# Second pass of an attention and expert block: x2 turned by VectorE by way of DRAM, with new orders on all engines

**Trace summary.** How to read it: one execution, slowest core, us unless ns; L and a number is a source line. 1 busy time by engine, 2 the same in 40 slices (tenths; PEclk the granted TensorE clock), 3 DMA queues, 4 the chain that set the end, 5 groups by cost and what they waited for, 6 DMA issues and landing times.

```text
span 1215.1 us, 18365 instructions
## 1 busy us (share of the span) xinstructions
PE 1202.4 (99%) x5680; PEld 987.7 (81%) x5680; DVE 1001.0 (82%) x2218; ACT 545.0 (45%) x1127; POOL 609.1 (50%) x458
## 2 busy tenths in 40 slices
PE   8999999999999999999999999999999999999998
PEld 5888878787877787887778888888888888888887
DVE  6988788988889888886788888888887888888775
ACT  4455454454454545454534343443434343443432
POOL 1443433333333443444556575766657576675741
PEclk9999999999999999999999999999999999999999
DMA  6565544444343343443231322313232231322201
GB/s 225 166 192 180 159 129 143 139 138 125 111 131 107 119 129 120 124 139 112 79 96 61 96 77 81 104 53 104 63 95 88 70 105 53 105 70 88 87 19 53
DMA packets 128515, 131.65 MB, mean 108 GB/s; under 512 B 12233, under 2 KB 82289, under 8 KB 128417
## 3 DMA queue, kind: packets, MB, share of 16 engines
q1 hardware_dynamic: 128416, 130.47, 34.6%
HBM read 80.62 MB, written 49.81 MB: 107 GB/s over the span
## 4 chain that ended last, share of the span: by engine, by line
PE 85%; DVE 5%; issue 4%; ACT 3%; DMA 1%; POOL 1%; SPq 0%; POOLq 0%; DVEq 0%; ACTq 0%
PE ps L1637 26%; PE ps L1638 26%; PE ps L1644 26%; PE ps L1853 3%; PE ps L1845 1%; DMA wm_in<-in_L_wmod_dram 1%; PE ps L1745 1%; DVE zk L1306 1%; DMA q_in<-q_scratch 1%; ACT exp_k L859 1%; ACT exp_q L830 1%; DVE qf L1282 1%; ACT exp_q L832 1%; POOL cn L725 1%; ACT exp_k L861 0%
## 5 line engine op out<-in xcount | busy, mean ns | idle before, releaser
L696 POOL TENSOR_TENSOR xn_lo<-xn,xn_hi 128x512 fp32r<-128x512 f32 x64 | 85.9, 1342 | 279.6 <-ACT xn_hi L821 279.6
L725 POOL TENSOR_TENSOR cn<-c,half 128x16 f32<-128x16 f32 x32 | 104.1, 3254 | 189.8 <-DVE c L1405 189.8
L830 ACT ACTIVATE exp_q<-qf 128x512 f32<-128x512 f32 x64 | 40.5, 632 | 150.5 <-DVE qf L1282 150.3
L1637 PE MATMUL ps<-wk_hi,xT_hi 128*128 128x512 f32 x256 | 101.8, 398 | 2.3 <-ACT xT_hi L815 2.3
L1637 PE MATMUL ps<-g_hi,qT_hi 128*128 128x512 f32 x256 | 103.2, 403 | 0.1
L1637 PE MATMUL ps<-v_hi,xT_hi 128*128 128x512 f32 x256 | 103.0, 402 | 0.0
L1637 PE MATMUL ps<-k_hi,xn_hi 128*128 128x512 f32 x256 | 102.7, 401 | 0.0
L1637 PE MATMUL ps<-wq_hi,xT_hi 128*128 128x512 f32 x256 | 102.5, 400 | 0.1
L1638 PE MATMUL ps<-wq_lo,xT_hi 128*128 128x512 f32 x256 | 101.4, 396 | 0.0
L1638 PE MATMUL ps<-wk_lo,xT_hi 128*128 128x512 f32 x256 | 101.3, 396 | 0.0
L1638 PE MATMUL ps<-k_lo,xn_hi 128*128 128x512 f32 x256 | 100.6, 393 | 0.0
(11 more groups left out here) (250 smaller groups left out, 3333.8 us busy)
## 6 DMA issues: line engine op xcount, KB each, us to landing
xin<-_attn_hidden_states_dram SPq DMA_DIRECT2D x64, 256.0 KB, 3.1
q_scratch<-qf SPq DMA_DIRECT2D x64, 256.0 KB, 3.3
xin<-_attn_hidden_states_dram SPq DMA_DIRECT2D x32, 512.0 KB, 4.2
q_in<-q_scratch SPq DMA_DIRECT2D x128, 128.0 KB, 2.9
out_dram<-qf SPq DMA_DIRECT2D x64, 256.0 KB, 2.0
xn_scratch<-xn SPq DMA_DIRECT2D x62, 256.0 KB, 2.0
xq<-xn_scratch SPq DMA_DIRECT2D x248, 64.0 KB, 2.5
wm_in<-in_L_wmod_dram SPq DMA_DIRECT2D x4, 1024.0 KB, 6.1
```

The costliest lines, as they stand in the source:

```text
L696: nc.gpsimd.tensor_tensor(moved(xn_lo[:, 1 - s, :], i + 1), kept(xn[:, 1 - s, :], i + 1), moved(f32(xn_hi[:, 1 - s, :]), i + 1), ALU.subtr ...
L725: nc.gpsimd.tensor_tensor(cn[:].rearrange("p h e -> p (h e)"), c2[:].rearrange("p h e -> p (h e)"), half[:], ALU.pow).then_inc(cn_done, 1)
L830: nc.scalar.activation(exp_q[:, s, :], zq[:, s, :], ACT.Relu, scale=-1.0).then_inc(rq_done, 1)
L1637: nc.tensor.matmul(dst, ah, bh, start=start and n == 0, stop=False)
```

**Old kernel.**

- median of 3 runs: 1216.73 us (1216.63 to 1216.82)
- profiled execution: 1216.84 us, span 1215.1 us, clock 1.0
- TensorE busy: 1202.4 us (99%)
- VectorE busy: 1001.0 us (82%)
- ScalarE busy: 545.0 us (45%)
- GpSimd busy: 609.1 us (50%)
- chain that ended last, by engine: PE 85%, DVE 5%, issue 4%, ACT 3%, DMA 1%, POOL 1%
- DMA: 131.65 MB, mean 108 GB/s

**Computes.**

```python
def reference(...):
    x = L0_attn_hidden_states                                   # (1, 8192, 512) f32
    mod = (silu(L0_c) @ L0_wmod).reshape(1, 6, 1, -1)
    sa, ca, ga, sb, cb, gb = ...                                # ga, gb kept at least 0.25 away from 0
    h = layernorm(x) * (1 + ca) + sa
    # linear attention, 16 heads of 32
    q, k = elu(h @ Wq.T + bq) + 1, elu(h @ Wk.T + bk) + 1
    v = h @ Wv.T + bv
    KV = einsum('bhsd,bhsm->bhmd', k, v)                        # sums over all 8192 rows
    Z = 1 / (einsum('bhsd,bhd->bhs', q, k.sum(axis=2)) + 1e-6)
    x = x + ga * (einsum('bhsd,bhmd,bhs->bshm', q, KV, Z).reshape(...) @ Wo.T + bo)
    h = layernorm(x) * (1 + cb) + sb
    # mixture of 8 experts of 32 inner channels, top 2
    Vf = h @ fWv.T + fbv
    r = Vf @ Wg.T + bg
    c = sqrt(sum((Wp Vf)**2, -1)) / sqrt(8)                     # 8 experts x 8 probes
    s = ln(r, g_r, b_r) + sigmoid(alpha) * ln(c, g_c, b_c)      # over the 8 experts
    topv, sel = top_k(s, 2); w = softmax(topv)
    delta = sum over e of (silu(Vf @ W1[e].T + b1[e]) @ W2[e].T + b2[e]) * w_e
    return x + gb * (Vf + delta)
```

**Patch.** For pairs 2 and later, x2 is written by ScalarE with its columns regrouped, stored to a scratch tensor in DRAM, and loaded again as four quarters of columns, each into 32 partitions of `x2q`. VectorE transposes it by 32x32 blocks into the same PSUM bank, and TensorE's transposes of x2 are left out. Pairs 0 and 1 keep the old way. The orders of the steps of all engines change: TensorE does both out products first and then the fused products of the pair before; VectorE has its residuals nearer the start of a step and the new transposes at its end; ScalarE and GpSimd are ordered to match, and GpSimd takes the low part of the queries from pair 3 on.

```diff
@@ -116,6 +116,7 @@
     J = T // 2
     xt = x.rearrange("a (t p) d -> (a t p) d", p=P)
     ot = out.rearrange("a (t p) d -> (a t p) d", p=P)
+    x2_dram = nc.dram_tensor("x2_scratch", [T * P, D], F32, kind="Internal").ap()
     xn_dram = nc.dram_tensor("xn_scratch", [T * P, D], F32, kind="Internal").ap()
     q_dram = nc.dram_tensor("q_scratch", [T * P, D], F32, kind="Internal").ap()
@@ -226,6 +227,7 @@
         outer = sb("outer", [P, P], F32, late)
         x1 = sb("x1", [P, 6 * D], F32, late)
         qks = sb("qks", [P, 2, D], F32, late)
+        x2q = sb("x2q", [P, 2, D], F32, late)
         den = sb("den", [P, 2, HEADS], F32, late)
         den_eps = sb("den_eps", [P, 2, HEADS], F32, late)
         zr = sb("zr", [P, 2, HEADS], F32, late)
@@ -396,6 +398,9 @@
         x1_done = sem("x1_done")
         x2_done = sem("x2_done")
         x2T_psum = sem("x2T_psum")
+        x2T_turned = sem("x2T_turned")
+        x2_out = [sem("x2_out0"), sem("x2_out1")]
+        x2_back = [sem("x2_back0"), sem("x2_back1")]
         x2Th_done = sem("x2Th_done")
         x2Tl_done = sem("x2Tl_done")
         f_psum = sem("f_psum")
@@ -644,6 +649,21 @@
             sp.wait_ge(q_out[0], landed(T - 2, 0))
             sp.wait_ge(q_out[1], landed(T - 1, 1))
+            def x2_store(j, h):
+                sp.wait_ge(x2_done, 2 * j + h + 1)
+                sp.dma_start(x2_dram[rows(2 * j + h), :], xn[:, h, :]).then_inc(x2_out[h], 16)
+
+            def x2_load(j, h):
+                sp.wait_ge(x2_out[h], 16 * (j - 1))
+                wait_count(sp, x2T_turned, 2 * (j - 3) + h + 1)
+                for i in range(KB):
+                    sp.dma_start(x2q[DH * i:DH * (i + 1), h, :].rearrange("p (g f) -> p g f", f=P),
+                                 x2_dram[rows(2 * j + h), i * P:(i + 1) * P].rearrange("(g t) f -> t g f", t=DH)).then_inc(x2_back[h], 16)
+
+            def result_store(j, h):
+                sp.wait_ge(fin_done, 2 * j + h + 1)
+                sp.dma_start(ot[rows(2 * j + h), :], out_t[:, h, :]).then_inc(stored[h], 16)
+
             def step_b(j):
                 if live(j + 2, J):
                     sp.wait_ge(qz_done, j + 1)
@@ -652,9 +672,13 @@
                     sp.wait_ge(xb_done, j + 1)
                     bx_load(j + 1)
                 for h in range(2):
+                    if live(j, J):
+                        x2_store(j, h)
+                for h in range(2):
+                    if live(j, J):
+                        x2_load(j, h)
                     if live(j - 2, J):
-                        sp.wait_ge(fin_done, 2 * (j - 2) + h + 1)
-                        sp.dma_start(ot[rows((j - 2) * 2 + h), :], out_t[:, h, :]).then_inc(stored[h], 16)
+                        result_store(j - 2, h)
             sweep_pairs(step_b, 2, J + 1)
             sp.wait_ge(stored[0], landed(T - 2, 0))
@@ -759,21 +783,27 @@
             probe_norms(0)
             router_scale(0)
+            probe_norms(1)
+            q_times_ks(4)
+            row_scale(2)
+            biased_x(3)
+            router_scale(1)
+            queries_low(3)
+
             def step_b(j):
-                if live(j - 1, J):
-                    probe_norms(j - 1)
                 if live(j + 2, J):
+                    pool.wait_ge(qz_done, j + 2)
                     q_times_ks(j + 2)
                 if live(j, J):
                     row_scale(j)
                 if live(j + 1, J):
+                    queries_low(j + 1)
+                probe_norms(j - 1)
+                router_scale(j - 1)
+                if live(j + 1, J):
                     biased_x(j + 1)
-                if live(j - 1, J):
-                    router_scale(j - 1)
-                if live(j + 1, J) and j > 2:
-                    queries_low(j + 1)
-
-            sweep_pairs(step_b, 2, J)
+
+            sweep_pairs(step_b, 3, J)
         @block.scalar
@@ -873,7 +903,10 @@
             def x2T_high(j, h):
                 t = 2 * j + h
-                act.wait_ge(x2T_psum, t + 1)
+                if j < 2:
+                    act.wait_ge(x2T_psum, t + 1)
+                else:
+                    act.wait_ge(x2T_turned, t - 3)
                 wait_count(act, y_v_done, t - 1)
                 nc.scalar.copy(xT_hi[:, h, :], bank_x2T).then_inc(x2Th_done, 1)
@@ -916,7 +949,10 @@
                 wait_count(act, shift_done, j)
                 nc.scalar.activation(neg_mean[:, h:h + 1], row_sum[:, h:h + 1], ACT.Copy,
                                      scale=-1.0 / D).then_inc(neg_mean_done, 1)
-                wait_count(act, x2T_psum, t - 1)
+                if j < 3:
+                    wait_count(act, x2T_psum, t - 1)
+                else:
+                    act.wait_ge(x2_out[h], 16 * (j - 2))
                 act.wait_ge(neg_mean_done, t + 1)
                 nc.scalar.activation(xn[:, h, :], x1_of(j, h), ACT.Square, bias=neg_mean[:, h:h + 1],
                                      accum_out=sq_sum[:, h:h + 1]).then_inc(sq_sum_done, 1)
@@ -928,7 +964,8 @@
             def normalised(j, h):
                 act.wait_ge(shift_done, j + 1)
-                nc.scalar.activation(xn[:, h, :], x1_of(j, h), ACT.Identity, bias=shift[:, h:h + 1],
+                dst, src = (xn[:, h, :], x1_of(j, h)) if j < 2 else (quarters(xn[:, h, :]), natural(x1_of(j, h)))
+                nc.scalar.activation(dst, src, ACT.Identity, bias=shift[:, h:h + 1],
                                      scale=rstd[:, h:h + 1]).then_inc(x2_done, 1)
             q_exponential(T - 2, 0)
@@ -965,37 +1002,49 @@
             qT_high(2, 0)
             qT_high(2, 1)
+            x2T_high(1, 1)
+            exponentials(0)
+            den_plus_eps(3)
+            aT_high(0, 0)
+            functions(1)
+            deviations(2, 0)
+            aT_high(0, 1)
+            deviations(2, 1)
+            variances_eps(2)
+            normalised(2, 0)
+            normalised(2, 1)
+            qT_high(3, 0)
+            qT_high(3, 1)
+            den_plus_eps(4)
+            x2T_high(2, 0)
+
             def step_b(j):
-                if live(j - 1, J):
-                    x2T_high(j - 1, 1)
-                if live(j - 2, J):
-                    exponentials(j - 2)
-                if j == 2:
-                    den_plus_eps(3)
-                    aT_high(0, 0)
-                if live(j - 1, J):
-                    functions(j - 1)
-                if live(j - 2, J) and j > 2:
-                    aT_high(j - 2, 0)
+                x2T_high(j - 1, 1)
+                exponentials(j - 2)
                 if live(j, J):
                     deviations(j, 0)
-                if live(j - 2, J):
-                    aT_high(j - 2, 1)
+                aT_high(j - 2, 0)
                 if live(j, J):
                     deviations(j, 1)
                     variances_eps(j)
-                    normalised(j, 0)
-                    normalised(j, 1)
+                aT_high(j - 2, 1)
                 if live(j + 1, J):
                     qT_high(j + 1, 0)
+                    qT_high(j + 1, 1)
+                if live(j, J):
+                    normalised(j, 0)
+                functions(j - 1)
+                if live(j, J):
+                    normalised(j, 1)
+                if live(j + 2, J):
+                    den_plus_eps(j + 2)
                 if live(j, J):
                     x2T_high(j, 0)
-                if live(j + 1, J):
-                    qT_high(j + 1, 1)
-                if live(j + 2, J):
-                    den_plus_eps(j + 2)
-
-            sweep_pairs(step_b, 2, J + 1)
+
+            sweep_pairs(step_b, 3, J)
+            exponentials(J - 1)
+            aT_high(J - 1, 0)
+            aT_high(J - 1, 1)
         @block.vector
@@ -1375,6 +1424,12 @@
                 t = 2 * j + h
                 dve.wait_ge(x2Th_done, t + 1)
                 nc.vector.tensor_tensor(xT_lo[:, h, :], bank_x2T, f32(xT_hi[:, h, :]), ALU.subtract).then_inc(x2Tl_done, 1)
+
+            def turned_x2(j, h):
+                dve.wait_ge(x2_back[h], 64 * (j - 1))
+                dve.wait_ge(x2Tl_done, 2 * j + h)
+                nc.vector.transpose(bank_x2T.rearrange("p (j g t) -> p g j t", j=KB, g=KB),
+                                    x2q[:, h, :].rearrange("p (g j f) -> p g j f", g=KB, j=KB)).then_inc(x2T_turned, 1)
             def qT_low(j, h):
                 t = 2 * j + h
@@ -1562,61 +1617,42 @@
             denominators(4)
             finished(0, 1)
             variances(1)
-            qT_low(3, 0)
+            turned_x2(2, 0)
             x2T_low(2, 0)
+            turned_x2(2, 1)
             scores(1)
-            qT_low(3, 1)
             def step_b(j):
-                if live(j - 1, J):
-                    x2T_low(j - 1, 1)
-                if live(j - 2, J):
-                    weights(j - 2)
-                if live(j - 1, J):
-                    biased(j - 1, 0)
-                    biased(j - 1, 1)
+                x2T_low(j - 1, 1)
+                weights(j - 2)
```

(99 more changed lines are left out.)

**Estimate beforehand.** The prediction took TensorE to bound the second pass, with VectorE nearly as near afterwards: 30 x 0.63 = 19 us less, and 1 or 2 us for the pass's start and last pair, gave 1198 us, range 1186 to 1217.

**After the run.** Slower: a run takes 1.5% more time than it did.

The changed kernel takes 1234.72 us (median of 4 runs, 1233.80 to 1234.97) against 1216.68 us before: 18.0 us slower, ratio 1.0147 with an interval of 1.0129 to 1.0164. The profiled execution took 1234.66 us, with a span of 1232.9 us.

What follows compares the result with a forecast made beforehand.

Steps and rivals of the forecast that it cites:

- TensorE saves 0.88 us a pair: Second pass, TensorE: two groups of four x2 transposes removed in each of 30 pairs, about 0.44 us a group, 26 us at most.
- forecast floor of 18.40: Second pass: TensorE's least time for a pair of tiles after the change, 19.28 - 0.88 = 18.40 us.
- VectorE's transposes cost 0.72 us each: Second pass, VectorE: two new 32x32 block transposes into PSUM, 0.72 us each as in the first pass, 1.44 us a pair.
- VectorE's work will fill 17.8 us of a pair, which fits under TensorE's 18.40, so steps take 18.4 to 18.8 us: Second pass: VectorE's own work grows from about 16.3 to 17.8 us, 0.6 us to spare; likeliest step 18.65 us.
- The 0.63 us a pair that was forecast as a gain: Second pass steps: likeliest 18.65 us a pair, 0.63 us shorter over 30 pairs, 19 us less.
- one exposed wait: VectorE's queue in the new order: transpose, ScalarE's copy, subtraction, a wait nothing hides, about 0.7 us.
- The strongest rival: VectorE stands at the new transpose for the DRAM round trip, 1.5 us or more a pair: 19.8 us steps, 1232 us; slower 0.15.
- 1 or 2 us for the start of the pass and the last pair: Ends of the second pass: 1 or 2 us set against the gain, the last pair's exposed chain staying.

**Why the prediction was wrong: the step hangs on GpSimd and VectorE together, and the last pair is no longer covered.**

Forecast were 1198 us and a gain; measured were 1234.7 us and a loss of 18.0 us (1.5%). The terms of the forecast add up to 1199 us, not 1198 (1216.7 - 18.9 + 1.5), which changes nothing.

**Main cause.** The new orders, more than the new way of turning x2, make the kernel slower: with the orders alone and x2 turned by TensorE as before it took 1229.3 us, 12.4 of the 18.0 us. In the steady part they tie GpSimd and VectorE into a loop of 19.5 us, over the 19.27 us of before, so that the 0.88 us a pair taken off TensorE brings nothing. With GpSimd's add of x and bias (xb) cut to a quarter, and nothing else, the kernel took 1222.2 us, most steps 18.8 us. Which of the reordered lines closes the loop wasn't separated, and no order that opens it was run. At the end, the last step has no out products to cover VectorE's router weights, and the last fused products, which stood ahead of the turn of these weights before, now stand behind it. TensorE stands still for 4.1 us there, and for 3.0 us with the new orders alone. The time after pair 29 grew by 8.9 us, the largest single piece of the loss.

**TensorE saves 0.88 us a pair: right.** With both the xb add and the block transposes cut to a quarter, most steps took 18.34 to 18.56 us, with TensorE busy all the time in the shortest, against a forecast floor of 18.40.

**VectorE's transposes cost 0.72 us each: right, and beside the point.** They measured 0.727 us. Cut to a quarter alone they moved the kernel from 1234.7 to 1232.2 us (one run), most of it at the two ends, and the mean step from 19.495 to 19.479.

**VectorE's work will fill 17.8 us of a pair, which fits under TensorE's 18.40, so steps take 18.4 to 18.8 us: the step that failed.** They take 19.5 us. The 0.63 us a pair that was forecast as a gain came out as a loss of 0.22, which is most of the distance between the two times (some 25 of 37 us). I took the bound of a step as the largest sum of work on one engine, plus one exposed wait. The step is a path over two engines: q_times_ks, the scales, queries_low and the 3.35 us probe norm on GpSimd (9.15 us), variances on VectorE (1.15), router scale and xb on GpSimd (3.4), and scores to scaled_q on VectorE (5.7), whose first operation ends only when xb has ended. That adds up to 19.4 us. GpSimd was busy 65% of the time, so I left it out of the sum; but the order around it leaves its 5.75 us of idle time inside the loop, where it waits for qz. Nor did VectorE fill 17.8 us: from 900 to 1000 us it was busy 83.6% of the time, 16.3 us a pair, against 15.9 before. It took on 1.45 us of transposes and lost about as much of another kind, which is the next point.

**A price that I had no term for: VectorE's operations are held up by GpSimd's.** In the changed kernel a 128x32 operation of scores began at 911.74 and ended at 912.57, 0.05 us after GpSimd's xb; the mean was 646 ns, with the orders alone 1978 ns, with xb cut to a quarter 169 ns. `gated` grew from 681 to 1444 ns beside GpSimd's queries_low. The trace before had the sign in the open, small operations of 0.7 to 1.2 us that take 0.2 us in the last pair, and I didn't ask what they ran beside. VectorE by line in the kernel before, 700 to 1190 us, and one of these operations in the timelines of GpSimd and VectorE, with the xb that it ends behind:

```profile
L1447 DVE TENSOR_TENSOR s<-s 128x16 f32<-128x16 f32 x25 | 29.8, 1191 | 0.9
L1428 DVE SCALAR_TENSOR_TENSOR zf<-csum,cn 128x16 f32<-128x16 f32 x26 | 29.5, 1136 | 0.9
...
L1444 DVE TENSOR_TENSOR s<-rcg,rrs 128x32 f32<-128x32 f32 x25 | 18.3, 732 | 0.0
```

```profile
898.07 2.43 POOL L706 TENSOR_TENSOR xb<-xin,bo_ga 128x1024 f32<-128x1024 f32 x1
```

```profile
899.37 1.17 DVE L1428 SCALAR_TENSOR_TENSOR zf<-csum,cn 128x16 f32<-128x16 f32 x1
```

The held time was about 2.5 us a pair before and 1.2 us after, so VectorE's busy time hardly grew when it took the transposes. The Trainium skill, GPSIMD Engine Reference, section Specifications, says that GpSimd's SBUF interfaces are shared with VectorE and contend with its instructions that have two SBUF inputs. The traces agree for xb, qks and queries_low: transposes and subtractions from PSUM in the same stretch kept their 0.73 and 0.69 us. They differ for the probe norm cn, beside which a VectorE operation with two SBUF inputs kept its 0.69 us (rows in the last section).

**The strongest rival, standing at the transpose for the DRAM round trip with 1232 us: nearly the right time, for the wrong reason.** In the steady part VectorE waited 7.4 us before 50 of the transposes, 0.3 us a pair where I had put 1.5. With loads that never wait for the store the step stayed at 19.47 us. The way over DRAM, loads and block transposes together, costs 5.4 us over the new orders alone, nearly all of it at the ends. Only with the loop out of the way (xb cut to a quarter) did it show in the steady part, where each of the eight steps over 19.2 us followed a step with a wait for the loads. At the start of the new scheme VectorE waits 3.19 us at the first transpose, and TensorE then 3.58 us:

```profile
636.32 0.73 DVE L1431 STREAM_TRANSPOSE ps<-x2q 128x512 f32<-128x512 f32 x1 [3.19 <-DMA x2q<-x_scratch]
```

```profile
643.13 0.47 PE L1900 MATMUL ps<-ident,ws 128*128 128x128 f32 x1 [3.58 <-DVE ws L1542]
```

(VectorE's and TensorE's timelines of the changed kernel.) In the last pair loads free of the round trip saved 3.5 us (one run), but 2.8 us of that are a clock that stayed at 1.00, as told under the next point.

**1 or 2 us for the start of the pass and the last pair: mis-sized.** It was 3.0 us up to pair 2 and 8.9 us after pair 29. The chain from the last fused product to the last turn did stay, at 9.87 us in both kernels. Of what grew, 7.6 us lie ahead of the last turn and 1.2 us behind it. TensorE's 4.1 us of waiting is followed by a lower clock:

```profile
1207.00:1213.20 6.20, 6.20 (x25) 6.15 (x26) 1.35 (x3) 0.92 (x3) 0.00 (x0) 0.52 0.00 0
```

(One window of the changed kernel: us, busy time of PE, PEld, DVE, ACT and POOL, clock, DMA share, GB/s. The mean granted clock is 0.52, near the 1.2 GHz level.) The fused products ran from 1207.44 to 1213.89, 6.5 us, and those of the pair before from 1189.99 to 1193.90, 3.9 us. That is 2.5 us on top of the wait. With loads that never wait for the store, TensorE waited 3.42 us there and the clock stayed at 1.00; with the orders alone it waited 3.00 us and the clock fell, to a mean of 0.72 over the 5.6 us behind the wait. So how long the wait was doesn't tell, in these three, whether the clock falls. Putting the last fused products first gave 3.1 us back. How the rest of the 8.9 us divides between the order and the late x2 wasn't separated fully: with the orders alone the time after pair 29 is 6.2 us above before.

**What to carry to other kernels.**

Before a gain is read from the busiest engine's work, walk one step of the pipeline around every engine that waits, the half-idle ones too: an idle gap that begins right after one partner's result and ends with another's may be a link of a loop. Add up that loop; if its length is the step, shorten one link to test it. When several different cuts all leave the step at the same length, look for the operation whose duration changes from run to run: it is absorbing what you saved. And price the first and the last step by themselves whenever work is moved to where only a later pair's products cover it.

**What the runs showed of the hardware.**

A small VectorE operation with two inputs in SBUF that meets a wide two-input operation of GpSimd ends 0.03 to 0.07 us after GpSimd's, however small it is: 2.39 us for 128x16 elements beside a qks of 2.39 us, and 0.83, 1.48 or 2.00 us for the same 128x32 operation as it began later or earlier in an xb (the changed kernel, the one with narrow transposes, the one with the orders alone). The wider gated (128x512, 0.69 us by itself) began at 903.75 in the changed kernel, during a queries_low that ended at 904.64, and ended at 905.19, 0.55 us behind it: what is added is the rest of GpSimd's operation. It isn't so beside every GpSimd operation. In the run with the last fused products first, gated with its two SBUF inputs kept its 0.69 us inside the 2.90 us of cn, a power of 128x16 elements; both rows are from its timeline:

```profile
1212.55 2.90 POOL L749 TENSOR_TENSOR cn<-c,half 128x16 f32<-128x16 f32 x1 [10.65 <-DVE c L1460]
1212.71 0.69 DVE L1475 SCALAR_TENSOR_TENSOR hz<-th,zf 128x512 f32<-128x512 f32 x1 [0.24 <-ACT th L939]
```

So GpSimd's being busy alone doesn't hold VectorE up. What sets cn apart, its small size or the power, these runs don't show. The operation that is held counts as busy in the profile, with no wait named. In the kernel before, three small operations of 1136, 1191 and 732 ns, which take 0.17 to 0.19 us in its last pair, held some 2.5 us a step of this kind inside VectorE's 83% of busy time (900 to 1000 us).
